# Decoder block on eight cores: first inputs in paired loads, the flag's transpose behind the scores, the second unit's queries ahead of the branch, branch arms exchanged

## What was changed

The 12 loads of 256 KB that bring the key weights, the first half of the context and the value weights (four each) become 6 loads of 512 KB, each of two 128-row chunks; ScalarE waits, for either chunk of a pair, on the pair's semaphore. On TensorE the flag's transpose goes from ahead of `scores(0, 2)` to behind `scores(0, 3)`, and the wait for the turned rows of unit 1 and `query(1, 0..3)` come out of `attention`, ahead of the branch. On ScalarE, VectorE and TensorE the condition is turned round, so that the general arm stands first and the other one in `Else`; SyncE's branch stays. The program has no warm-up work for TensorE ahead of the first input, before or after.

```diff
@@ -239,11 +239,11 @@
 
         @block.sync
         def _(sp):
-            for c in range(DC):
-                cols = slice(c * P, (c + 1) * P)
-                sp.dma_start(rows[:, c, :], w_k[cols, :]).then_inc(w_loaded[c], 16)
-                sp.dma_start(raw[:, c, :], ctx_t[cols, 0:NT]).then_inc(ctx_loaded[c], 16)
-                sp.dma_start(rows[:, DC + c, :], w_v[cols, :]).then_inc(w_loaded[DC + c], 16)
+            for h in range(0, DC, 2):
+                cols = slice(h * P, (h + 2) * P)
+                sp.dma_start(rows[:, h:h + 2, :], w_k[cols, :].rearrange("(c p) n -> p c n", p=P)).then_inc(w_loaded[h], 16)
+                sp.dma_start(raw[:, h:h + 2, :], ctx_t[cols, 0:NT].rearrange("(c p) n -> p c n", p=P)).then_inc(ctx_loaded[h], 16)
+                sp.dma_start(rows[:, DC + h:DC + h + 2, :], w_v[cols, :].rearrange("(c p) n -> p c n", p=P)).then_inc(w_loaded[DC + h], 16)
             for n, bias in enumerate((b_k, b_v)):
                 sp.dma_start(biases[:, n, :], bias.rearrange("(a n) -> a n", a=1).to_broadcast([P, D])).then_inc(biases_loaded[n], 16)
             sp.dma_start(const[:, :], packed).then_inc(consts_loaded, 16)
@@ -334,14 +334,14 @@
         def _(act):
             copy = ACT.Copy
             for c in range(DC):
-                act.wait_ge(w_loaded[c], 16)
+                act.wait_ge(w_loaded[c - c % 2], 16)
                 nc.scalar.activation(wk_hi[:, c, :], rows[:, c, :], copy).then_inc(first_hi, 1)
-                act.wait_ge(ctx_loaded[c], 16)
+                act.wait_ge(ctx_loaded[c - c % 2], 16)
                 nc.scalar.activation(ctx_hi[0][:, c, :], raw[:, c, :], copy).then_inc(first_hi, 1)
-                act.wait_ge(w_loaded[DC + c], 16)
+                act.wait_ge(w_loaded[DC + c - c % 2], 16)
                 nc.scalar.activation(wv_hi[:, c, :], rows[:, DC + c, :], copy).then_inc(first_hi, 1)
             for c in range(DC):
-                act.wait_ge(ctx_loaded[c], 32)
+                act.wait_ge(ctx_loaded[c], 32 - 16 * (c % 2))
                 nc.scalar.activation(ctx_hi[1][:, c, :], raw[:, c, :], copy).then_inc(ctx1_hi_done, 1)
                 act.wait_ge(w_loaded[2 * DC + c], 16)
                 nc.scalar.activation(wq_hi[:, c, :], rows[:, c, :], copy).then_inc(wq_hi_done, 1)
@@ -443,10 +443,10 @@
                 attended(1, masked)
 
             act.wait_ge(flag_set, 1)
-            with act.If(act.value_load(general[0:1, 0:1], min_val=0, max_val=1) == 0):
+            with act.If(act.value_load(general[0:1, 0:1], min_val=0, max_val=1) == 1):
+                attention(True)
+            with act.Else():
                 attention(False)
-            with act.Else():
-                attention(True)
 
             for b in range(UNITS):
                 for c in range(HC):
@@ -697,12 +697,12 @@
 
             dve.wait_ge(tg_ready, 1)
             dve.wait_ge(flag_set, 1)
-            with dve.If(dve.value_load(general[0:1, 0:1], min_val=0, max_val=1) == 0):
+            with dve.If(dve.value_load(general[0:1, 0:1], min_val=0, max_val=1) == 1):
+                attention(True)
+                ffn(True)
+            with dve.Else():
                 attention(False)
                 ffn(False)
-            with dve.Else():
-                attention(True)
-                ffn(True)
 
 
         @block.tensor
@@ -839,16 +839,16 @@
             scores(0, 1)
             turn(1, 2)
             turn(1, 3)
-            turn_flags()
             scores(0, 2)
             scores(0, 3)
+            turn_flags()
+            pe.wait_ge(split_done, ready_count(("z", 1, TILES - 1)))
+            for e in range(DC):
+                query(1, e)
 
             def attention(masked):
                 if masked:
                     masked_values(0)
-                pe.wait_ge(split_done, ready_count(("z", 1, TILES - 1)))
-                for e in range(DC):
-                    query(1, e)
                 scores(1, 0)
                 turn(2, 0)
                 turn(2, 1)
@@ -917,12 +917,12 @@
                         down_tile(UNITS - 1, HC - c, j, large)
 
             pe.wait_ge(flag_set, 1)
-            with pe.If(pe.value_load(general[0:1, 0:1], min_val=0, max_val=1) == 0):
+            with pe.If(pe.value_load(general[0:1, 0:1], min_val=0, max_val=1) == 1):
+                attention(True)
+                ffn(True)
+            with pe.Else():
                 attention(False)
                 ffn(False)
-            with pe.Else():
-                attention(True)
-                ffn(True)
 
 
 def kernel(x, ctx_1024, mask_1xSxS2_ff0, g_xattn, g_ffn, L0_xattn_kernel_q, L0_xattn_kernel_k, L0_xattn_kernel_v,
```

## The computation

```python
# per batch element: x and ctx are 1024 x 512, all in fp32
def _L0_xattn_ref(q, k, v, mask, kernel_q, kernel_k, kernel_v, bias_q, bias_k, bias_v):
    qp = jax.nn.relu(jnp.einsum('bsd,de->bse', q, Wq) + bias_q)
    kp = jax.nn.relu(jnp.einsum('bsd,de->bse', k, Wk) + bias_k)
    vp = jax.nn.relu(jnp.einsum('bsd,de->bse', v, Wv) + bias_v)
    scores = jax.nn.relu(jnp.einsum('bqe,bke->bqk', qp, kp))
    logits = scores / jnp.sqrt(dk) + mask
    return jax.nn.relu(jnp.einsum('bqk,bke->bqe', logits, vp))

def _L0_ffn_ref(x, w_gate, w_up, w_down):     # int weights, HIDDEN = 1536, dequantised by 1/127
    h = jax.nn.silu(jnp.einsum('bsd,hd->bsh', x, wg)) * jnp.einsum('bsd,hd->bsh', x, wu)
    return jnp.einsum('bsh,dh->bsd', h, wd)

x = x + jnp.tanh(g_xattn[0]) * _L0_xattn_ref(_layernorm(x), ctx_1024, ctx_1024, mask, ...)
x = x + jnp.tanh(g_ffn[0]) * _L0_ffn_ref(_layernorm(x), w_gate, w_up, w_down)
```

## The kernel as it stood

| what | before |
| --- | --- |
| time, median of 3 runs (lowest to highest) | 270.83 us (269.56 to 288.38) |
| profiled execution, its own time | 268.31 us |
| its span, slowest core (all cores) | 266.3 us (262.0 to 266.3) |
| granted TensorE clock by core | 0.991 to 1.0 |
| TensorE matmul busy | 251.5 us, 94% of the span |
| VectorE, ScalarE busy | 132.0 us (50%), 96.3 us (36%) |
| bytes moved | 23.91 MB, mean 90 GB/s |

### One profiled run, no edit

One profiled execution on the slowest core, in us unless ns is written; L12 is line 12 of the kernel. 1 busy time (PEld: TensorE's weight loads), 2 busy tenths in 40 slices (PEclk: granted clock), 3 DMA queues, 4 the chain that ended last, 5 costly groups with the idle time before them and its releaser, 6 DMA issues.

```text
span 266.3 us, 2881 instructions; the slowest of 8 cores (262.0 to 266.3 us)
## 1 busy us (share of the span) xinstructions
PE 251.5 (94%) x1121; PEld 207.9 (78%) x1121; DVE 132.0 (50%) x218; ACT 96.3 (36%) x155; POOL 6.9 (3%) x15
## 2 busy tenths in 40 slices
PE   0999999999999959999999999999999999999992
PEld 0788888888888848888888888888888888888881
DVE  1556795999538964643555433322326222322433
ACT  3545541322729943442645232222121212122300
POOL 0000001017000000000000000000000000000000
PEclk9999999999999989999999999999999999999999
DMA  5999926939999300000000000000004000000004
GB/s 92 320 260 258 339 82 176 316 75 254 282 343 333 119 0 1 2 0 0 1 2 1 0 0 1 2 0 0 0 2 158 0 0 2 0 0 0 2 2 162
DMA packets 9667, 23.91 MB, mean 90 GB/s; under 512 B 944, under 2 KB 1328, under 8 KB 9648
## 3 DMA queue, kind: packets, MB, share of 16 engines
q1 hardware_dynamic: 6912, 14.23, 17.6%
q0 software_dynamic: 2736, 9.44, 12.2%
HBM read 21.56 MB, written 2.10 MB: 89 GB/s over the span
## 4 chain that ended last, share of the span: by engine, by line
PE 76%; DMA 8%; ACT 6%; DVE 6%; issue 2%; POOL 0%; SPq 0%; ACTq 0%
PE bank L876 33%; PE acc L889 8%; PE acc L890 8%; DMA gate_up<-wg_t_dram 6%; ACT bias_kv L405 3%; PE bank L714 3%; PE bank L715 3%; PE bank L713 3%; PE acc L713 3%; PE acc L714 3%; PE acc L715 3%; DVE small L499 3%; DMA raw<-ctx_t_dram 2%; PE bank L805 1%; PE bank L808 1%
## 5 line engine op out<-in xcount | busy, mean ns | idle before, releaser
L677 DVE TENSOR_TENSOR staged<-bank,staged 128x512 f32<-128x512 f32 x24 | 16.6, 692 | 63.5 <-PE bank L876 61.1
L876 PE MATMUL bank<-turned,gate_up 128*128 128x512 f32 x192 | 45.3, 389 | 0.0
L876 PE MATMUL bank<-shared,gate_up 128*128 128x512 f32 x192 | 45.1, 389 | 0.0
L876 PEld LDWEIGHTS bank<-turned,gate_up 128*128 128x128 f32 x192 | 36.0, 188 | 7.5
L876 PEld LDWEIGHTS bank<-shared,gate_up 128*128 128x128 f32 x192 | 36.0, 188 | 7.5
L889 PE MATMUL acc<-ffn_down,value_hidden 128*128 128x512 f32 x96 | 37.8, 393 | 0.0
L890 PE MATMUL acc<-ffn_down,value_hidden 128*128 128x512 f32 x96 | 37.4, 390 | 0.0
L462 ACT ACTIVATE value_hidden<-staged 128x512 fp32r<-128x512 f32 x24 | 15.2, 632 | 46.5 <-DVE staged L677 46.5
L457 ACT ACTIVATE staged<-bank 128x512 f32<-128x512 f32 x24 | 14.4, 598 | 41.6 <-PE bank L876 41.6
L679 DVE TENSOR_TENSOR value_hidden<-staged,value_hidden 128x512 fp32r<-128x512 f32 x24 | 16.6, 693 | 19.5 <-ACT value_hidden L462 19.5
L889 PEld LDWEIGHTS acc<-ffn_down,value_hidden 128*128 128x128 f32 x96 | 18.0, 188 | 3.7
(11 more groups left out here) (101 smaller groups left out, 360.1 us busy)
## 6 DMA issues: line engine op xcount, KB each, us to landing
gate_up<-wu_t_dram POOLq DMA_DIRECT2D x4, 768.0 KB, 16.5
ffn_down<-wd_t_dram POOLq DMA_DIRECT2D x3, 1024.0 KB, 8.4
gate_up<-wg_t_dram POOLq DMA_DIRECT2D x4, 768.0 KB, 18.3
raw<-ctx_t_dram SPq DMA_DIRECT2D x8, 256.0 KB, 9.3
rows<-x_dram SPq DMA_DIRECT2D x8, 256.0 KB, 11.3
raw<-mask_t_dram SPq DMA_DIRECT2D x4, 512.0 KB, 5.5
rows<-mask_t_dram SPq DMA_DIRECT2D x4, 512.0 KB, 6.5
out_dram<-rows SPq DMA_DIRECT2D x7, 256.0 KB, 2.1
```

The source lines that it names most:

```text
L677: nc.vector.tensor_tensor(s, bank[place["u", b, c] % BANKS][:, :], s, ALU.mult).then_inc(hid_full, 1)
L876: last = mm(dst[:, :], left, right, start=(i == 0 and not large), stop=(i == len(terms) - 1))
```

## Timing with the edit

Run time went down by 1.6%.

| | before | after |
| --- | --- | --- |
| time, median (lowest to highest) | 270.67 us (269.56 to 288.38) | 266.13 us (265.59 to 266.39) |
| ratio, 95% interval | | 0.9843 (0.9808 to 0.9878) |
| profiled execution, its own time | 268.31 us | 266.08 us |
| its span, slowest core (all cores) | 266.3 us (262.0 to 266.3) | 264.3 us (261.4 to 264.3) |
| granted clock by core | 0.991 to 1.0 | 0.999 to 1.0 |

The 288.38 us here, and a 269.25 us further down, are disturbed executions and are in no ratio. The change makes the kernel 1.6% faster, 4.2 us by the ratio (the medians differ by 4.5). The two profiled executions differ by only 2.2 us and their spans by 2.0.

A forecast was written before the change was run, and what follows sets the result against it. The prediction took TensorE, busy for 94% of the span, to bound the kernel, so its idle time and start count. Flag -4.5, first inputs +2.4 and branch +1.5 summed to -0.6 us: 270.0 us predicted, range 266.3 to 273.0.

The forecast's parts named there:

- the forecast's way to a slower kernel: Paired loads land only at 10.4 us (+4), the jump idles TensorE 3 us, the clock's fall takes 1.6 us: 274 us.
- Flag: TensorE ahead of `scores(0, 2)`: the 2.73 us wait for the flag's column and the slower matmuls behind it go, -4.5 us.
- the queries cover what ScalarE and VectorE have to do: Ahead of `scores(1, 0)`: four queries (48 matmuls, 10.9 us) cover relus, residuals and splits, though the flag is seen about 3 us later.
- First inputs: TensorE's start: two chunks each of key weights and context must be in, moving it from 6.89 to 9.3 us, +2.4 us.
- the landing of the first 1 MB at 8.7 us: First loads: 1 MB in at 8.7 us, as the four loads no longer share with two of value weights ahead.
- Branch: At the If: three engines now jump over the general code to the arm taken; 1.5 us exposed on TensorE.

## Review

### Why the prediction was right in its direction and low in its size

The forecast was 270.0 us, range 266.3 to 273.0; measured were 266.13 us, a ratio of 0.9843 (0.9808 to 0.9878). A change within 2% was called the likeliest, and so it came out; but the median lies just under the range (the ratio on the 270.83 us known at the time gives 266.6, just inside it), and the gain, 0.6 us in the forecast's sum, was 4.2 by the ratio. That sum gives 270.2 us rather than 270.0, and the forecast's way to a slower kernel, -4.5 + 4 + 3 + 1.6, gives 274.9 rather than 274; neither slip matters to what follows.

**The main cause** is TensorE's new order. Before, TensorE stood for 2.2 to 3.1 us ahead of the flag's transpose, in which it waited for a column that VectorE had not made yet, though the scores behind it were ready; on three of eight cores its clock fell in the next stretch (0.60 on core 5). With the transpose behind the scores and the four queries ahead of the branch, and nothing else changed, the kernel took 266.02 us against 270.16, and first score to FFN took 36.4 us on every core instead of 38.8 to 40.9. The other two parts cancel on top of it: with the order changed, the exchanged arms took the kernel from 266.02 to 264.01 us, and the paired loads took it back to 266.13.

- *Flag, forecast -4.5 us.* Right for the core it was read from: on core 5 the stretch was 40.9 us, and with the new order alone it is 36.4. That the queries cover what ScalarE and VectorE have to do until the second unit's scores was right too; TensorE had no wait there. What one profile could not tell is that this wait varies. It goes back to the landing of the third of eight pieces of FFN weights that ScalarE checks: the flag's column is ready 19.1 us after that check starts, or at the earliest 9.4 us after the first score. In two other kernels with the old order (the arms alone exchanged, the loads alone paired) the wait was up to 4.4 us and the stretch up to 42.7 and 43.2 us; behind the longest wait the clock was 0.50 for 4 us. The profiled execution of before took 268.31 us where its timed runs have a median of 270.67, while after has 266.08 and 266.13. So the timed gain is larger than the 2.0 us between the spans. The clock accounts for part of this. The timed runs leave no trace, but each core's mean clock is known for the 20 executions of before that were timed beside the experiments: in 11 of them the slowest core has 0.986 or 0.987, where no core of the profiled execution is below 0.991. In the profiles, cores at 0.986 or 0.987 with the loads alone paired lost 2.3 to 2.9 us beyond the wait, cores at 0.991 or 0.992 in before 1.6 to 1.8, and cores at 0.998 or above 0.1 to 0.2. That longer waits make up the rest is argued from the two other kernels.

- *First inputs, forecast +2.4 us.* The mechanism was right, the size too small: the first matmul moved from 6.89 to 10.65 us on core 5, and on the median core from 6.8 to 9.6, or to 10.3 with the paired loads alone. The step that failed was the landing of the first 1 MB at 8.7 us, because value weights would no longer stand ahead. In fact the context pair was only ready at 9.97, hardly earlier than the 10.36 at which the second context chunk was converted before, when the first value chunk had come in between: from 6 to 8 us core 5 moved 131 GB/s, where it moved 274 before. Why the pairs land at this rate stays open. With the paired loads alone the kernel took 274.17 us against 270.16, ratio 1.0137 (1.0076 to 1.0197). The Trainium skill, on the page DMA: Bandwidth & Descriptors, section Bandwidth, advises to batch DMAs to 1 MiB or more for three quarters of the peak rate; it states this for loads issued from GpSimd, and these are issued from SyncE. From 256 to 512 KB, the trace here shows no gain in landing, and the first consumer waits for data that it does not need yet.

- *Branch, forecast +1.5 us.* Right in sign, too large: 0.6 us on the median core, 0.9 on core 5. First score to FFN is 36.4 us with the old arms and 37.0 to 37.1 with the new ones. In this term lay the step that was left out: it priced the jump over the general arm that the exchange adds at the branch, and not the jump that it takes away at the end. The tail, from the last down product to the end, is 3.9 us with the arms exchanged and 5.4 to 5.8 with the old ones, 1.5 to 1.9 us less, and with TensorE's arm alone put back it is 5.5 again, with an instruction packet among the last stores and one store's issue on SyncE stretched from 0.3 to 0.4 us to 1.1 to 2.2. The Trainium skill, on the page Runtime: NRT & Kernel Launch, section Instruction fetch mechanics, says that a taken branch to a target outside what is held forces a DMA fetch of the target before execution goes on. The trace agrees with a fetch at the arm's end: four instruction packets in the last 11 us before, none after.

The terms as measured on core 5 close the sum, with the flag's and the branch's split by the kernel in which the order alone was changed: -4.5 for the flag, +3.8 for the start, -0.3 up to the first score, +0.9 for the branch, -1.9 for the tail, together -2.0 us, the difference of the spans (266.3 and 264.3). The forecast's sum of -0.6 was thus off by +1.4 at the start (and -0.3 on the way to the first score), -0.6 at the branch and -1.9 at the tail. The strongest way to the other side, loads at 10.4 us and a jump of 3 us with a fall of the clock, came half true: the start was as late as that on core 5, but TensorE stands for only 0.6 us at the branch and the clock stays at 1.00.

### What to carry to other kernels

A small operation that waits for another engine, like the transpose of a flag, belongs behind the work that is ready, and work that both arms need belongs ahead of the branch: the transpose's move took away the wait and the clock's fall behind it, the queries' move the 1.7 us at the branch. Follow such a wait back to its source before it is priced: this one hung on a weight load and was 2.2 to 4.4 us long. Which arm of an If stands first decides not only who jumps at the branch but who jumps at the end; look for instruction packets among the last stores. The first load should be as small as the first matmul needs: in this kernel pairs cost 2 to 4 us, and with single loads the changed kernel takes 264.01 us instead of 266.13.

### What the runs showed of the hardware

- TensorE's clock does not fall with every wait, and the length of the wait alone does not decide it. Before, cores 1 and 7 were idle for 2.2 and 3.1 us ahead of the flag's transpose and kept a clock of 1.00; cores 0 and 5, idle for 2.2 and 2.7 us, had a mean of 0.61 and 0.60 from 98 to 102 us. A wait of 1.7 us at the branch left it at 1.00 on all eight cores.
- A packet of instructions goes with more than its own time: beside one of about 16 KB on q8 at the end of the kernel, stores of 256 KB land in 4.4 us instead of 2.0, and on every core of that kernel SyncE takes 1.1 to 2.2 us to issue one store, instead of 0.3 to 0.4. On the slowest core of the kernel with the order alone changed it was the stores of 128 KB that landed late, in 3.4 us instead of 1.8.
- The branch's cost on TensorE depends on which arm is taken and on what lies ahead of it: 1.7 us with the flag just made and the near arm taken, nothing with four queries ahead of it, 0.6 us with those queries and the far arm.
